# Dividing queries and keys into bf16 parts on GpSimd in three cross attentions of a four-layer transformer kernel

## The diff under test

In blocks 1, 4 and 7 GpSimd makes all four instructions of each division, for queries and keys alike, with a semaphore between each two of them. VectorE and ScalarE leave these out there; in blocks 6 and 9 they keep them. The source of a division may be overwritten only when the item before has been divided (the new waits on `s.cut`). The TURNS strings are replaced for all engines, so the order of nearly all steps changes somewhat.

```diff
@@ -50,130 +50,82 @@
 
 
 TURNS = {
...
 }
 
 
@@ -718,6 +670,13 @@
     def stacks_of(j):
         return 3 if j // ITEMS == 4 else 2
 
+    POOL_CUTS = (1, 4, 7)
+
+    def k_rests_before(j):
+
+        m = FRONT_SEQ.index(j)
+        return sum(stacks_of(i) if i // ITEMS in POOL_CUTS else 1 for i in FRONT_SEQ[:m])
+
     def back_before(j):
 
         m = FRONT_SEQ.index(j)
@@ -1533,13 +1492,15 @@
                     a.wait_ge(s.rooms_clean, ROOMS[j // ITEMS][1])
                 a.wait_ge(consts_sem, V_ONES[s.n])
                 act(s.v_of[j // ITEMS][j % 2][:, :, :, 0:DH], bank[:, 0:TOK * D].rearrange("p (t h d) -> p t h d", t=TOK, h=H)).then_inc(s.f_out, 1)
-                yield from split_k(s, j)
+                if j // ITEMS not in POOL_CUTS:
+                    yield from split_k(s, j)
             return run
 
         def k_pieces(s, j, bank, full, bk):
             yield
             a.wait_ge(s.f_full, full)
             a.wait_ge(s.q_out, FRONT_SEQ.index(j) + 1)
+            a.wait_ge(s.cut, stacks_before(j))
             if bk is None:
                 i = act(s.natural_k, bank[:, S:2 * S])
             else:
@@ -1555,7 +1516,7 @@
                     a.wait_ge(s.k_out, FRONT_SEQ.index(j) + 1)
                     a.wait_ge(s.stack_out, 32 * (stacks_before(j) + stacks_of(j) - 1))
                 else:
-                    a.wait_ge(s.k_rest, FRONT_SEQ.index(j) + 1)
+                    a.wait_ge(s.k_rest, k_rests_before(j) + 1)
                 act(dst, t.unsqueeze(1).to_broadcast([128, dst.shape[1], S])).then_inc(s.k_copied, 1)
 
         def front_rope(s, b, j):
@@ -1927,7 +1888,7 @@
             for k, at in enumerate(K_PLACES[0:2]):
                 rest = t.unsqueeze(1) if k == 0 else cut[:, K_PLACES[2], :]
                 yield
-                v.wait_ge(s.k_copied, v.next(s.k_copied))
+                v.wait_ge(s.k_copied, 2 * k_rests_before(j) + k + 1)
                 tt(rest, t.unsqueeze(1), cut[:, at.start:at.start + 1, :], ALU.subtract).then_inc((s.k_rest, s.cut)[k], 1)
 
         def q_drained(bank, bias, dst):
@@ -1959,13 +1920,13 @@
                         ts(s.mask_of[j % 2], s.mask_u8[:, 0, :, :], BIG, -BIG, ALU.mult, ALU.add).then_inc(s.mask_ready, 1)
                 yield
                 v.wait_ge(s.f_full, full_before(j) + 2)
+                v.wait_ge(s.cut, stacks_before(j))
                 if bv is not None:
                     q_drained(bank, bv, s.natural_qv)
                 q_drained(bank, bq, s.natural_q).then_inc(s.q_out, 1)
-                if bv is not None:
-                    yield from q_pieces(s, j, s.natural_qv, 0)
-                yield from q_pieces(s, j, s.natural_q, 0 if bv is None else 1)
-                yield from split_k(s, j)
+                if j // ITEMS not in POOL_CUTS:
+                    yield from q_pieces(s, j, s.natural_q, 0)
+                    yield from split_k(s, j)
             return run
 
         def normalise(s, j, extra, room):
@@ -2605,6 +2566,17 @@
             g.e.memset(v2[:, :, :, DH + 1:], 0.0)
             return g.e.memset(v2[:, :, :, DH:DH + 1], 1.0)
 
+        def split(s, whole, cut, places, rests):
+            high, middle, low = (cut[:, at, :] for at in places)
+            whole = whole.unsqueeze(1)
+            g.e.tensor_copy(high, whole.to_broadcast([128, high.shape[1], S])).then_inc(s.k_copied, 1)
+            g.wait_ge(s.k_copied, 2 * rests + 1)
+            g.e.tensor_tensor(whole, whole, high[:, 0:1, :], ALU.subtract).then_inc(s.k_rest, 1)
+            g.wait_ge(s.k_rest, rests + 1)
+            g.e.tensor_copy(middle, whole.to_broadcast([128, middle.shape[1], S])).then_inc(s.k_copied, 1)
+            g.wait_ge(s.k_copied, 2 * rests + 2)
+            g.e.tensor_tensor(low, whole, middle[:, 0:1, :], ALU.subtract).then_inc(s.cut, 1)
+
         def front(s, b, j):
 
             n = j // ITEMS
@@ -2639,6 +2611,22 @@
                 for par in range(2):
                     clean(s.kz_of[6][1], par)
                 clean_v(s.v_of[6][1]).then_inc(s.rooms_clean, 1)
+            if n in POOL_CUTS:
+                m, first, rests = FRONT_SEQ.index(j), stacks_before(j), k_rests_before(j)
+                wholes = [s.natural_qv, s.natural_q, s.natural_k][3 - stacks_of(j):]
+                for k, whole in enumerate(wholes):
+                    is_k = k + 1 == len(wholes)
+                    yield
+                    if is_k:
+                        g.wait_ge(s.k_out, m + 1)
+                    else:
+                        g.wait_ge(s.q_out, m + 1)
+                    g.wait_ge(s.stack_out, 32 * (first + k))
+                    if n == 1:
+                        g.wait_ge(place_sem, 32)
+                    for z in streams:
+                        g.wait_ge(z.x_done, {1: 0, 4: 4, 7: 5}[n] * ITEMS)
+                    split(s, whole, s.pieces_of[n], K_PLACES if is_k else Q_PLACES, rests + k)
 
         def front_rope(s, b, j):
             yield from norm(s, b, j)
```

More of the change, by code:

```diff
@@ L52 @@
 TURNS = {
[L53 to L107, removed]
-        "1100130011001100110012001310100102001100200101001100210040101001210011001200210011001100100111010100110012002100"
-        "1100110021001100120011002100220012001100210031001100310011002300110011001200210011001100110011004200130012001100"
-        "1400220011001100110013002300110012001100110021001100420012001100110021001100110011003200110011001300110012001400"
-        "1200240041002100210011002200220014002100120011001100110011002100310022001100230021002200110012001100110031001100"
-        "3100110011004100101001001010051001100110011007100210011100110102100130017001600160018001710022001100110041001100"
-        "1400110013001500291008001010041003100100120011001410510031007001310061001100210010014001520012001100110103001200"
-        "40011100120011001600140013100510061001001210060011001001010010106001a0010100510031003001510042001200120103001100"
-        "1300120012001100220011002300140010100b10011004001310210111101001510090014001010011004100300141005300110016001100"
-        "2200210011002200220014001100151007100110031003001600101051007100300101003100400140011100320011002100110020010200"
-        "1001020012001300120011001100120022002300130013001400121005001600101002008010601050107001a10101002001130031004100"
-        "31010200130018010810090010100200101023002500150010106010k001810011003001110021001100210100100a0011010b010a001110"
-        "120012001100110013005200220020011100o01020010200180013100l010800610011002001810011001100110011002100220013002210"
-        "03100510011001100210011051008100i0011001101050101010201020105001a0013001h00102002101151003001200211002100l001010"
-        "401010011200830010017001e101001011010100130011001400151002100j00200122004100210011004001400180015001510011001200"
-        "120012001300160013001200110013001101050014001100100110010200110032002a001200170012001400170015002010140012102100"
-        "2010120010101100210012200300101011001200111002001500100102001101120013012201130011001101010021002101200130014200"
-        "1500150012001d"),
@@ L125 @@
-    "vector": ("0011101100101101011200200301101010110100101011011101110013001100401101001110100200100110010111100300310010011001"
-        "0010101011001201010021001201300101001020101001011110200200100112100100110011002001130010210021101200101141001300"
-        "1200100100100100301013001100210021001400210011001100201011003110220100101010100101001001010020010100121011102100"
-        "2100130011001001001111003010020011001301100103002100120010200100210010201110110010100100410010011101201010012010"
-        "0200120010013001010010012100130011003011020021003110120030011100121002001100210021001100530010010200200102001101"
-        "1100201002002110020013001100120021100210011003101110011011002010010012102010100102001001011010010101011002010011"
-        "0110020101012001010010020100110021010101010020010200100101001300340011002100120011001200220022002100210013002200"
-        "1200420010100100110011100200100110010200101021001300100122001200210011001100210023002200220022003100120012001100"
-        "1200310020100200120111101001020010101001110023002200120021002200210011001200220022002100110022001200110011002200"
-        "2100211002001110100111010100201101001100130032001200210022002100110012002200220022003100120012001200110021004100"
-        "2200201001100101010102100101002101111001301010011011110031001200210042001100210013001100210011002200110022001100"
-        "2100110021001100140041001300310010101100201052001100301020010100100101001100130011100200120111001210010021001100"
-        "1100120010010110010010010110110011100500130022002200310030012001100111003200210012002100110034001100110011002100"
-        "4400110011003100110033001110010011104100130014100200430022001101100100101100131011001101110011001200230021001100"
-        "1200201001010100101003110100130101001100220010012100110021003100110020011100310013001100110011001100210011001100"
```

(113 more changed lines are left out.)

## The program it belongs to

```python
# L0_xattn: its products of masked queries and keys are divided in the same way
# L1_xattn
qh = (q @ w_q).reshape(b, t, N_HEADS, D_K).transpose(0, 2, 1, 3)
kh = (k @ w_k).reshape(b, s, N_HEADS, D_K).transpose(0, 2, 1, 3)
ac = einsum('bhtd,bhsd->bhts', qh + b_u, kh)
bd = left_shift(einsum('bhtd,hmd->bhtm', qh + b_v, ph))
attn = softmax(where(mask, (ac + bd) / sqrt(D_K), -inf))
# L2_xattn
scores = where(mask, einsum('bhmd,bhnd->bhmn', q, k), -1e10)
attn = softmax(scores / sqrt(DK), axis=3)
```

## Baseline

| what | value |
|---|---|
| median of three runs | 2101.93 us (2101.62 to 2104.7) |
| the profiled execution | 2097.62 us, span 2095.8 us |
| TensorE matmul, busy | 1739.7 us (83%) |
| VectorE, busy | 1438.6 us (69%) |
| ScalarE, busy | 1037.2 us (49%) |
| GpSimd, busy | 461.5 us (22%) |
| mean granted TensorE clock | 0.927 |

### One profiled run, no edit

How to read it: one execution, slowest core, us unless ns; L and a number is a source line. 1 busy time by engine, 2 the same in 40 slices (tenths; PEclk the granted TensorE clock), 3 DMA queues, 4 the chain that set the end, 5 groups by cost and what they waited for, 6 DMA issues and landing times.

```text
span 2095.8 us, 39934 instructions
## 1 busy us (share of the span) xinstructions
PE 1739.7 (83%) x14536; PEld 1350.4 (64%) x14536; DVE 1438.6 (69%) x4894; ACT 1037.2 (49%) x2588; POOL 461.5 (22%) x448
## 2 busy tenths in 40 slices
PE   6588999999998577778999688899978966775886
PEld 5455687777776355555888576766647855553785
DVE  6688524787877478787888765777775456567743
ACT  3277524766765456656433254445533535641343
POOL 3300110000002000000455400000165454313453
PEclk9899999999999689889999898999988999985998
DMA  5234067000000878877200323333205643322456
GB/s 178 73 82 117 18 223 247 1 1 1 1 1 24 256 203 245 236 202 218 81 1 1 89 68 84 89 76 74 70 23 157 207 141 93 93 65 113 133 179 203
DMA packets 210604, 228.95 MB, mean 109 GB/s; under 512 B 15509, under 2 KB 178733, under 8 KB 209769
## 3 DMA queue, kind: packets, MB, share of 16 engines
q1 hardware_dynamic: 205416, 216.10, 36.3%
q0 software_dynamic: 4992, 10.30, 1.4%
HBM read 130.96 MB, written 94.98 MB: 108 GB/s over the span
## 4 chain that ended last, share of the span: by engine, by line
PE 48%; DVE 22%; DMA 13%; ACT 6%; POOL 5%; issue 4%; SPq 2%; DVEq 0%; ACTq 0%; POOLq 0%
PE banks L746 41%; DMA stacks<-region 3%; ACT P L1512 3%; PE banks L1061 3%; DMA skew<-region 2%; SPq L2680 2%; DMA back<-mask,block_to 2%; POOL sorted L2568 2%; DVE region L1918 2%; DVE P L1838 2%; DVE negm L1849 2%; DMA kz<-stacks 1%; DVE route L1838 1%; ACT region L1512 1%; DVE skew_room L1838 1%
## 5 line engine op out<-in xcount | busy, mean ns | idle before, releaser
L2504 POOL TENSOR_TENSOR norms<-norms,consts 128x2 f32<-128x2 f32 x112 | 81.6, 730 | 1242.4 <-DVE norms L1842 1242.0
L1512 ACT ACTIVATE P<-P,negm 128x256 f32<-128x256 f32 x512 | 240.8, 499 | 120.7 <-DVE negm L2110 64.7
L1512 ACT ACTIVATE P<-banks 128x512 f32<-128x512 f32 (+2 forms) x392 | 187.9, 511 | 163.2 <-PE banks L746 161.4
L1849 DVE TENSOR_REDUCE negm<-banks 128x2 f32<-128x512 f32 (+1 forms) x264 | 148.8, 590 | 34.3 <-PE banks L746 31.0
L746 PE MATMUL banks<-kz,qs 128*128 128x256 bf16 (+1 forms) x512 | 123.7, 277 | 35.4 <-DMA kz<-stacks 14.7
L1512 ACT ACTIVATE region<-banks 128x384 f32<-128x384 f32 (+4 forms) x221 | 108.7, 506 | 84.3 <-PE banks L746 59.4
L746 PE MATMUL banks<-bands,identb 128*128 128x160 bf16 (+1 forms) x768 | 142.4, 246 | 0.0
L746 PE MATMUL banks<-xnT,region 128*128 128x256 f32 x544 | 139.2, 390 | 3.6 <-ACT xnT L1512 3.4
L746 PE MATMUL banks<-region 64*128 64x256 f32 (+6 forms) x922 | 124.8, 356 | 11.9 <-ACT region L1512 6.1
L746 PE MATMUL banks<-qs,kz 128*128 128x256 bf16 (+2 forms) x512 | 113.5, 265 | 23.0 <-DMA kz<-stacks 8.9
L746 PE MATMUL banks<-qv,region 128*128 128x256 bf16 (+2 forms) x512 | 113.3, 263 | 15.9 <-ACT P L1512 13.4
(11 more groups left out here) (288 smaller groups left out, 4467.0 us busy)
## 6 DMA issues: line engine op xcount, KB each, us to landing
stacks<-region SPq DMA_DIRECT2D x178, 192.0 KB, 3.0
sorted<-qs SPq DMA_DIRECT2D x4, 4160.0 KB
skew<-region SPq DMA_DIRECT2D x64, 256.0 KB, 3.9
qs<-stacks SPq DMA_DIRECT2D x24, 408.0 KB
kz<-stacks SPq DMA_DIRECT2D x48, 192.0 KB
skew<-region SPq DMA_DIRECT2D x64, 128.0 KB, 3.3
skew_room<-skew SPq DMA_DIRECT2D x32, 256.0 KB
P<-skew SPq DMA_DIRECT2D x32, 256.0 KB, 3.9
```

Source lines behind the costliest of these rows:

```text
L1512: return a.e.activation(o, i, f, **kw)
L1849: return v.e.tensor_reduce(o, a, AX, op, negate=negate)
L2504: g.e.tensor_tensor(room[:, :, 0], room[:, :, 0], pows[:, :], ALU.pow).then_inc(done, 1)
```

## Expected

No engine alone was taken to bound the kernel where the change acts; 8 to 15 us won, 3 to 6 given back and a scatter of several us left about 7 us, giving 2095 us, range 2070 to 2112.

## Timing with the edit

The kernel now needs 2.1% more time.

The changed kernel takes 2143.36 us (median of nine runs, 2141.24 to 2155.7) against 2101.99 us for the kernel before in the same rounds (median of ten): 41 us more by the medians. The ratio is put at 1.0207, 95% interval 1.0187 to 1.0227, so the change is slower by about 2%, clear of the noise. The profiled execution spans 2136.6 us.

A forecast was written before the change was run, and what follows sets the result against it.

The forecast's parts named there:

- a scatter of several us: Whole kernel: the new order of steps was expected to scatter the time by several us.
- The gain from a lighter VectorE: First stretch (block 1's fronts) and second (block 4): a shorter VectorE queue lets products start earlier, winning 8 to 15 us.
- a division would be longer: Divisions moved to GpSimd: each some 0.2 us longer, 2.7 us there, with each step crossing a semaphore.
- The 2.5 us of the prediction: Query divisions before the move: 0.948 + 0.486 + 0.645 us and a subtraction of about 0.42 us, 2.5 us each.
- The moved work itself: Divisions: 100 us off VectorE, 35 us off ScalarE; 56 divisions, 153 us, added to GpSimd, hidden in its mostly idle queue.
- VectorE held up beside GpSimd, with the longer way of the keys: VectorE instructions slowed beside GpSimd, and the keys' longer way, give back 3 to 6 us.
- The way to the other side: GpSimd's 153 us hold up VectorE; stacks come later in blocks 1 and 4: about 2112 us; chance of slower 0.25.

## Looking back

### Why the prediction was wrong

The prediction was 2095 us, slightly faster than the 2102 us of the kernel before; the changed kernel took 2143 us. In what follows, a block's length is counted between VectorE's last additions into x, in one profiled execution of each kernel. The main cause of the slowdown is not the moved work but the new order in which every engine serves its streams, above all in blocks 3 and 8 to 11, where no instruction changed its engine. The kernel before, with that order in these blocks and nothing else changed, went from 2100 to 2134 us (ratio 1.0158); the changed kernel, with the old order put back there and its divisions left on GpSimd, fell from 2143 to 2114 us.

- **The step that failed.** The prediction put the new order of steps down as "a scatter of several us" and gave it nothing in its sum. In blocks 3 and 8 to 11 alone it measured 29 to 34 us, all to one side, more than all that the sum held. The diff replaces the order strings of all five engines, over the whole kernel. In block 3, TensorE is busy for 311 of 320 us and has little slack to hide an order in. It turned (transposed) P for both streams back to back instead of placing another product between the turns, and its wait for VectorE's copies out of the bank went from 4.7 to 14.3 us; the block became 8.8 us longer. In blocks 8 to 11 of the kernel with the new order and nothing moved, 19.4 us of the 34.8 lost were idle time of TensorE, and 15.4 were products that took longer while the mean granted clock was 0.86 instead of 0.89.
- **The gain from a lighter VectorE: 8 to 15 us in blocks 0, 1 and 4.** There was none on balance. The changed kernel's block 4 came out 1.2 us shorter, but it did so by 1.7 us too when only the order of blocks 3 and 8 to 11 was changed; blocks 0 and 1 together were 6.3 us longer. With divisions on GpSimd in blocks 4 and 7 alone, the new order in blocks 4 to 7 and the old one elsewhere, the kernel was level with before (ratio 1.0004). TensorE's waits in block 4 for the stacks to come back through DRAM and for VectorE, first before, then changed:

```profile
PE banks L746 <- DMA kz<-stacks: 14.7, 3, 11.7
PE banks L746 <- DMA qv<-stacks: 9.6, 1, 9.6
PE banks L746 <- DVE negm L2090: 12.5, 17, 1.8
PE banks L1153 <- DVE region L2160: 8.2, 14, 2.2
```

```profile
PE banks L705 <- DMA kz<-stacks: 25.5, 8, 5.3
PE banks L705 <- DMA qv<-stacks: 16.5, 2, 8.5
PE banks L705 <- DVE negm L2051: 6.9, 11, 1.9
PE banks L1112 <- DVE region L2121: 1.9, 6, 0.6
```

  The waits for VectorE fell from 20.7 to 8.8 us, as the prediction wanted, and those for the stacks grew from 24.3 to 42.0 us and took it back. That the moved divisions lengthen the second is borne out by two runs: with the divisions on GpSimd and the other engines in the old order these waits were 44.1 us, and with only the order of blocks 3 and 8 to 11 changed 26.7 us. That a division would be longer was foreseen, at 0.2 us each. It was longer by more: 3.0 us on GpSimd on average, where VectorE's undisturbed instructions add up to 2.2 us. The 2.5 us of the prediction used means that a few long ones had raised (35 of 40 casts of 512 columns took 0.43 us, the other five 2.0 to 2.5).
- **The moved work itself.** 100 us off VectorE and 35 us off ScalarE were forecast. By their durations the instructions that left add up to some 97 and 35 us, so the count was right, but busy time fell by 65.7 and 22.6 us only, as other instructions of VectorE took 24 us longer and instructions that overlap count once. GpSimd gained 167.7 us, where 153 were forecast: its casts were sized from one of 2048 columns at 0.73 and 0.49 us and took 0.82 to 1.01 and 0.61 to 0.69 us. The largest part of VectorE's longer instructions is one group: its 128 squares of P in block 1 took 798 ns on average instead of 686, 14 us.
- **VectorE held up beside GpSimd, with the longer way of the keys: 3 to 6 us given back.** The mechanism was there and its size was off. With all divisions on GpSimd, block 3 and the blocks from 8 on in their old order, the kernel was still 12 us over before, and blocks 0 and 1 were 9.6 us longer; with block 1's divisions back on VectorE and ScalarE, and the old order up to block 3, it was level. Under the old order everywhere but in GpSimd up to block 7, the moved divisions cost 38 us. So the new order of the blocks up to 7, block 3 left out, won back about 26 us of what the move costs, and the order of the other blocks lost more.
- **The way to the other side** was seen with its direction, about 2112 us by GpSimd's work and late stacks. That is close to the 2114 us of the moved work without the new order in blocks 3 and 8 to 11. It is in part luck, as it expected later stacks to lengthen block 4 too, which was 1.7 us longer in that run, and it leaves out the larger cause.

How much of the 9.6 us in blocks 0 and 1 is due to the held-up squares and how much to later stacks was not separated, nor which steps cost most in blocks 9 to 11, nor whether the lower clock there follows from TensorE's longer waits.

### What to carry to other kernels

When a change brings new step orders, judge it in two parts, and first compare the blocks in which no work moved: here 37.9 of 40.7 us showed there at once. Where engine orders are fixed, keep the old order in every block that the move doesn't touch, and price a new one from the tightest block: here two swapped steps per round made a nearly full TensorE wait. Before moving work off an engine with a high busy share, look for a DMA round trip behind that work: here the slower engine ahead of the trip lengthened the wait for it by 17.7 us in one block, while the relief shortened the waits for VectorE by 11.9.

### What the runs showed of the hardware

VectorE's f32 product of 512 columns (both inputs in SBUF) takes 0.69 us, and up to 1.31 us while GpSimd casts or subtracts. In the changed kernel's trace the 54 of 128 such products that overlap a GpSimd instruction average 0.95 us and the other 74 average 0.69 us, by comparing start and end times; in the kernel before, seven overlap other work of GpSimd, mostly instructions on two columns, and take 0.69 us. So a busy GpSimd alone did not slow them. The Trainium skill, "SBUF — State Buffer", section "Who interferes with whom", says that a VectorE instruction with two SBUF inputs contends with a GpSimd instruction that reads SBUF; the 0.95 us on average and 1.31 us at most beside GpSimd's casts and subtractions agree.

GpSimd's division of one f32 tile of 256 columns into three bf16 parts took 3.0 us on average, against 2.2 us for VectorE's undisturbed instructions. Its second cast (512 columns) took 0.61 to 0.69 us, VectorE's 0.43 us in 35 of 40 cases; the first (768 columns) took 0.82 to 1.01 us on GpSimd and 0.95 us on VectorE.

An order of instructions on GpSimd, the least busy engine (29%), was worth 17 us: between two runs that differ in nothing but GpSimd's order from block 8 on, the time went from 2157.5 to 2140.6 us.
